# Local attention layers: band masks and maxima terms of a head's four tiles as products over the whole bank, put ahead of the score products

## The diff under test

The two mask tables become one, `bands`, of 640 columns: the first 128 hold the band without the window before, and then the band follows four times. In `scores_of_pair` each quarter now starts its bank with one mask product (512 columns, or 448 for the second half), adds one `neg_sel` product of the same columns, and then adds the four score products. In `maxima_of_pair` each quarter starts with one mask product of 512 columns, and the four score products are added. A pair's scores had 50 products and have 26; a pair's maxima had 32 and have 20. The waits stand where they stood. One load of `bands` takes the place of two loads of the mask tables.

```diff
--- before.py
+++ after.py
@@ -90,8 +90,7 @@
 
     r, t = np.arange(P)[:, None] % WINDOW, np.arange(2 * WINDOW)[None, :]
     band = np.where((t >= r) & (t <= r + WINDOW), 0, MASKED)
-    c["mask_k"] = band.astype(bf)
-    c["mask_q"] = np.stack([np.where(t >= WINDOW, band, MASKED), band], 1).astype(bf)
+    c["bands"] = np.concatenate([np.where(t >= WINDOW, band, MASKED)] + [band] * TILES, 1).astype(bf)
     neg = np.zeros((2, 64, CHUNKS, 64))
     for n in range(CHUNKS):
         neg[:, 2 * n:2 * n + 2, n] = -1
@@ -951,7 +950,7 @@
                   ((66, 1), (66, 2), (66, 2), (66, 2)), ((67, 0), (67, 1), (67, 2), (68, 1)), ((68, 2), (69, 0), (69, 1), (69, 2)),
                   ((70, 0), (70, 1), (70, 2), (70, 2)), ((71, 2), (72, 0), (72, 0), (72, 1)))
 LATE_MAXIMA_AT = ((71, 0), (71, 1))
-SPARE_A, SPARE_B = 392, 64
+SPARE_A, SPARE_B = 520, 64
 
 
 def local_attention_layers(nc, io, xs):
@@ -973,7 +972,7 @@
 
         tab = ring(DEPTH, "tab", [P, 2, TILES, 2, HD_B])
         w_qkv, scales = ring(DEPTH, "w_qkv", [P, 3 * INNER]), ring(DEPTH, "scales", [P, 2, HD_B])
-        mask_k, mask_q = sb("mask_k", [P, P], BF16), sb("mask_q", [P, 2, P], BF16)
+        bands = sb("bands", [P, (TILES + 1) * P], BF16)
         neg_sel = sb("neg_sel", [P, CHUNKS, 64], BF16)
         hT = ring(2, "hT", [P, SEQ])
         sq, rot = ring(2, "sq", [P, 2 * INNER]), ring(2, "rot", [P, 2 * INNER])
@@ -1016,7 +1015,7 @@
         xa_in xa_sb fin_ps fin_sb st_sb mv_sb lnf_sb rf_sb y_sb out_stored""", "b")
 
     heads = "p (h d) -> p h d"
-    EARLY, LATE = 16 * (DEPTH * 4 + 3), 16 * DEPTH * (5 + 3 * len(HID_PARTS))
+    EARLY, LATE = 16 * (DEPTH * 4 + 2), 16 * DEPTH * (5 + 3 * len(HID_PARTS))
     ZEROED, CLEARED = 6, 4
 
     def halves(ap):
@@ -1111,7 +1110,7 @@
         sp.wait_ge(rope["pT_kept"], 16 * BATCH)
         for l in range(DEPTH):
             load_front_weights(l)
-        for dst, name in ((mask_k, "mask_k"), (mask_q, "mask_q"), (neg_sel, "neg_sel")):
+        for dst, name in ((bands, "bands"), (neg_sel, "neg_sel")):
             sp.dma_start(dst[:], io[name]).then_inc(S["early_in"], 16)
         yield
         for b in TWO:
@@ -1185,21 +1184,23 @@
             q, k, m = QT[u % 2], KT[u % 2], mT[u % 2]
             for e in TWO:
                 rows = slice(64 * e, 64 * e + 64)
-                pe.matmul(ps[64:P, S0 + e, 0:WINDOW], ident_b[rows, rows], mask_q[rows, 0, 0:WINDOW], start=True, stop=True, skip_group_check=True)
+                pe.matmul(ps[64:P, S0 + e, 0:WINDOW], ident_b[rows, rows], bands[rows, 0:WINDOW], start=True, stop=True, skip_group_check=True)
+            for e in TWO:
+                for half in TWO:
+                    rows, at = slice(64 * e, 64 * e + 64), slice(WINDOW * half, SEQ)
+                    pe.matmul(ps[64 * half:64 * half + 64, S0 + e, at], ident_b[rows, rows], bands[rows, P:P + SEQ - WINDOW * half],
+                              start=True, stop=False, skip_group_check=True)
+            for e in TWO:
+                for half in TWO:
+                    rows, at = slice(64 * e, 64 * e + 64), slice(WINDOW * half, SEQ)
+                    pe.matmul(ps[64 * half:64 * half + 64, S0 + e, at], neg_sel[rows, c, :], m[rows, at], start=False, stop=False, skip_group_check=True)
             for j in range(TILES):
-                for step in range(3):
-                    for e in TWO:
-                        for half in TWO:
-                            w, rows = 2 * j + half, slice(64 * e, 64 * e + 64)
-                            at = slice(WINDOW * w, min(WINDOW * (w + 2), SEQ))
-                            o = ps[64 * half:64 * half + 64, S0 + e, at]
-                            if step == 0:
-                                pe.matmul(o, k[rows, c, WINDOW * (w + 1):WINDOW * (w + 2)], q[rows, c, at],
-                                          start=True, stop=False, skip_group_check=True)
-                            elif step == 1:
-                                pe.matmul(o, neg_sel[rows, c, :], m[rows, at], start=False, stop=False, skip_group_check=True)
-                            else:
-                                last = pe.matmul(o, ident_b[rows, rows], mask_k[rows, 0:at.stop - at.start], start=False, stop=True, skip_group_check=True)
+                for e in TWO:
+                    for half in TWO:
+                        w, rows = 2 * j + half, slice(64 * e, 64 * e + 64)
+                        at = slice(WINDOW * w, min(WINDOW * (w + 2), SEQ))
+                        last = pe.matmul(ps[64 * half:64 * half + 64, S0 + e, at], k[rows, c, WINDOW * (w + 1):WINDOW * (w + 2)], q[rows, c, at],
+                                         start=False, stop=j == TILES - 1, skip_group_check=True)
             last.then_inc(S["sT_ps"], 1)
 
         def project_tile(n, g):
@@ -1280,17 +1281,17 @@
                 pe.wait_ge(S["QT_sb"], TILES * (u + 1))
                 pe.wait_ge(S["KT_sb"], TILES * (u + 1))
             q, k = halves(QT[u % 2][:]), halves(KT[u % 2][:])
+            for e in TWO:
+                for half in TWO:
+                    rows = slice(64 * e, 64 * e + 64)
+                    pe.matmul(ps[64 * half:64 * half + 64, first + e, :], ident_b[rows, rows], bands[rows, P * half:P * half + SEQ],
+                              start=True, stop=False, skip_group_check=True)
             for i in range(TILES):
-                for step in TWO:
-                    for e in TWO:
-                        for half in TWO:
-                            w, rows = 2 * i + half, slice(64 * e, 64 * e + 64)
-                            o = ps[64 * half:64 * half + 64, first + e, P * i:P * i + P]
-                            if step == 0:
-                                pe.matmul(o, q[rows, c, WINDOW * w:WINDOW * (w + 1)], k[rows, c, WINDOW * w:WINDOW * (w + 2)],
-                                          start=True, stop=False, skip_group_check=True)
-                            else:
-                                last = pe.matmul(o, ident_b[rows, rows], mask_q[rows, min(w, 1), :], start=False, stop=True, skip_group_check=True)
+                for e in TWO:
+                    for half in TWO:
+                        w, rows = 2 * i + half, slice(64 * e, 64 * e + 64)
+                        last = pe.matmul(ps[64 * half:64 * half + 64, first + e, P * i:P * i + P], q[rows, c, WINDOW * w:WINDOW * (w + 1)],
+                                         k[rows, c, WINDOW * w:WINDOW * (w + 2)], start=False, stop=i == TILES - 1, skip_group_check=True)
             last.then_inc(S["max_ps"], 1)
 
         def begin_last_half(h):
```

## The program it belongs to

```python
DEPTH = 2; HEADS = 8; DIM_HEAD = 64; WINDOW = 64; QK_SCALE = 8.0
def local_attention(q, k, v):
    b, h, n, d = q.shape
    w = n // WINDOW
    bq = q.reshape(b, h, w, WINDOW, d) * QK_SCALE
    ...
    bk, bv = (look_around(bk), look_around(bv))      # each window with the one before it
    ...
    sim = jnp.einsum('bhwid,bhwjd->bhwij', bq, bk)
    mask = (i < j) | (i > j + WINDOW) | (j == -1)
    sim = jnp.where(mask, -jnp.finfo(sim.dtype).max, sim)
    attn = jax.nn.softmax(sim, axis=-1)
    out = jnp.einsum('bhwij,bhwjd->bhwid', attn, bv)
    return out.reshape(b, h, n, d)
```

## Baseline

| what | before |
|---|---|
| median of 3 runs | 1285.24 us (1284.0 to 1287.99) |
| the profiled execution's own time | 1286.57 us |
| span in its profile | 1284.8 us |
| TensorE matmuls busy | 1171.9 us, 91% of the span, 15947 |
| TensorE weight loads busy | 627.2 us, 49% |
| VectorE busy | 914.6 us, 71% |
| ScalarE busy | 678.9 us, 53% |
| GpSimd busy | 563.7 us, 44% |

### One profiled run, no edit

How to read it: one execution, slowest core, us unless ns; L and a number is a source line. 1 busy time by engine, 2 the same in 40 slices (tenths; PEclk the granted TensorE clock), 3 DMA queues, 4 the chain that set the end, 5 groups by cost and what they waited for, 6 DMA issues and landing times. The chain is left out here.

```text
span 1284.8 us, 37792 instructions
## 1 busy us (share of the span) xinstructions
PE 1171.9 (91%) x15947; PEld 627.2 (49%) x15947; DVE 914.6 (71%) x1496; ACT 678.9 (53%) x1074; POOL 563.7 (44%) x644
## 2 busy tenths in 40 slices
PE   5467999999999998997999999999999999999987
PEld 3223333333333333235666656665666566666654
DVE  7898787979786665755677677666766686777534
ACT  3325657666665555644355455545554555455443
POOL 4055456363735310445544544454356436544400
PEclk9687999999999999998899999999999999999999
DMA  2432335162524343005101220122022112202200
GB/s 63 121 88 48 89 71 123 43 139 41 123 58 90 99 128 75 18 1 132 48 19 40 55 56 10 48 55 56 10 56 63 31 44 56 56 10 56 56 27 17
DMA packets 61075, 77.74 MB, mean 61 GB/s; under 512 B 9154, under 2 KB 46828, under 8 KB 59884
## 3 DMA queue, kind: packets, MB, share of 16 engines
q1 hardware_dynamic: 60908, 75.33, 24.3%
HBM read 40.21 MB, written 19.92 MB: 47 GB/s over the span
## 5 line engine op out<-in xcount | busy, mean ns | idle before, releaser
L1872 POOL TENSOR_TENSOR b_W<-b_W,b_rot 128x512 f32<-128x512 f32 x128 | 160.6, 1273 | 271.5 <-DVE b_rot L1771 271.4
L748 ACT ACTIVATE a_E<-ps 128x768 f32<-128x768 f32 (+1 forms) x192 | 168.9, 880 | 134.9 <-PE ps L425 132.3
L603 DVE TENSOR_REDUCE a_mN<-ps 128x2 f32<-128x256 f32 (+3 forms) x256 | 202.6, 818 | 52.6 <-PE ps L399 52.1
L439 PE MATMUL ps<-a_E,a_v 128*36 128x512 f32 (+3 forms) x1024 | 178.9, 449 | 16.2 <-DVE a_Ot L623 8.7
L1234 PE MATMUL ps<-b_w_qkv,b_hT 128*128 128x512 f32 x384 | 186.5, 617 | 1.1 <-DVE b_v L1708 0.9
L1770 DVE TENSOR_TENSOR b_W<-ps,b_tab 128x512 f32<-128x512 f32 x128 | 87.9, 687 | 122.2 <-ACT b_sq L1529 122.1
L1519 ACT ACTIVATE b_E<-ps 128x512 f32<-128x512 f32 x128 | 69.5, 594 | 159.8 <-PE ps L1202 159.7
L1826 POOL TENSOR_TENSOR b_W<-b_W,b_rn 128x512 f32<-128x512 f32 x128 | 129.9, 1042 | 1.9
L393 PE MATMUL ps<-a_k,a_q 48*64 48x128 bf16 (+3 forms) x1024 | 79.1, 309 | 26.3 <-DMA a_k<-split_rows 16.7
L439 PEld LDWEIGHTS ps<-a_E,a_v 128*36 128x36 f32 x1024 | 45.7, 113 | 114.9 <-issue 64.0
L1234 PEld LDWEIGHTS ps<-b_w_qkv,b_hT 128*128 128x128 f32 x384 | 67.5, 191 | 69.6 <-issue 64.1
(11 more groups left out here) (241 smaller groups left out, 2556.7 us busy)
## 6 DMA issues: line engine op xcount, KB each, us to landing
a_Pq<-kept_probs SPq DMA_DIRECT2D x128, 72.0 KB
b_v_even<-b_v SPq DMA_DIRECT2D x16, 520.0 KB, 5.1
b_v_even<-b_v SPq DMA_DIRECT2D x16, 390.0 KB, 6.2
split_rows<-a_s SPq DMA_DIRECT2D x16, 384.0 KB, 2.6
a_q<-split_rows SPq DMA_DIRECT2D x32, 192.0 KB, 4.4
a_k<-split_rows SPq DMA_DIRECT2D x32, 192.0 KB, 5.3
split_rows<-a_s SPq DMA_DIRECT2D x16, 256.0 KB, 2.1
b_xT<-xs SPq DMA_DIRECT2D x16, 256.0 KB, 2.9
```

The costliest lines, as they stand in the source:

```text
L439: last = pe.matmul(ps[64 * e:64 * e + NODES * AUG, PV, P * j:SEQ], v2[:, j, at:at + NODES * AUG], E[g % 2][:, e, E_OFF[j]:E_OFF[j] + E_COL ...
L603: dve.tensor_reduce(mN[G_ % 2][:, i, 2 * pp:2 * pp + 2], ps[:, first:first + 2, off:off + P * i + P], AX_X, ALU.max).then_inc(S["max_sb"], 1)
L748: act.activation(E[g % 2][:, :, CHUNK_OFF[c]:CHUNK_OFF[c] + n], ps[:, S0:S0 + 2, 0:n], ACT.Exp, scale=SCALE_A).then_inc(S["E_sb"], 1)
L1872: pool.tensor_tensor(w, w, r, ALU.add).then_inc(S["add_sb"], 1)
```

## A guess before measuring

The prediction took TensorE to bound the local stage. It put 2 us on the scores and 0.8 us on the maxima, some returned as waits, so 2 us off 1285.2: 1283.2 us, range 1278.5 to 1286.6.

## Measured

The kernel needs nearly the same time, 0.26% less.

The changed kernel takes 1281.66 us (median of 20 runs, 1278.56 to 1284.59) against 1284.24 us of the kernel before (median of 20 runs). The ratio is 0.9974, 95% interval 0.9967 to 0.998, about 3.3 us less. It is taken over all runs and not from the two medians, which are 2.6 us apart. The profiled execution took 1282.19 us, with a span of 1280.4 us.

A forecast was written before the change was run, and what follows sets the result against it.

The forecast's parts named there:

- within 0.3%: Whole kernel: the class of a time within 0.3% of the kernel before, given a chance of 0.66.
- TensorE as the bound: Local stage: TensorE, busy 198.42 of 200 us at full granted clock, sets the time; what it loses mostly leaves the end.
- Columns are paid, not products: Scores and maxima: four quarters run side by side; four old mask steps cost 0.22 us, one new step 0.22 us.
- The short step's excess as the only gain: Scores: a short step costs some 3 ns over its columns; eight for two long ones save about 0.03 us a pair.
- The maxima: Maxima blocks: four short steps become one, saving about 0.01 to 0.015 us each, 0.8 us over 64 pairs.
- A gain given back as waits: Maxima: some gain returns as waits for banks that VectorE empties; 2 us in all is taken off.
- Long products that run two at a time: Scores and maxima: three long steps a pair cost 0.22 us more each, 42 us, about 1327 us; slower by over 0.3%: 0.08.
- The faster case: Scores and maxima: each of 12 short steps gives 10 ns where instructions queue, 8 us, 1277.5 us; faster by over 0.3%: 0.26.

## Afterwards

### Why the prediction held, and where a step of it was too small

The kernel went from 1284.24 to 1281.66 us, ratio 0.9974 (0.9967 to 0.998), about 3.3 us less by the ratio and 2.6 us by the medians. The prediction was 1283.2 us, 2 us less than the 1285.2 us measured then, in a range of 1278.5 to 1286.6, with "within 0.3%" as the likeliest class. Direction, range and class came out, though the interval of the ratio reaches just past 0.3%. Of the 1.5 us between 1283.2 and 1281.66 us, 1.0 us is the kernel before, whose median of 20 runs is 1284.24 us. What makes up the gain did not come out as the prediction had it: it had no term for the order of the products, and that its total came near is in part luck.

**The main cause.** More than half of the gain comes from the order, not from the length or number of the products. Each block of scores begins with two small bfloat16 products of 64 columns. Before the change a float32 product came behind them; now it is a bfloat16 mask product. With that alone changed, tile by tile and with 50 products as before, a block fell from 1.488 to 1.458 us and the kernel's ratio was 0.9988. With all masks and maxima terms ahead, but in products of 128 columns, the block took 1.450 us and the ratio was 0.9985. With the long products as well it is 1.433 us and 0.9974. So, of the 0.055 us that a block lost:

| part of the change | a block, us | over 64 blocks, us |
|---|---|---|
| a mask product instead of a float32 one ahead in each tile | 0.030 | 1.9 |
| masks and maxima terms together, float32 steps in a row | 0.008 | 0.5 |
| products of 512 and 448 columns for those of 128 | 0.017 | 1.1 |
| sum | 0.055 | 3.5 |

The maxima give the rest: the slot that holds four blocks of them lost 0.085 us, 0.029 more than its scores explain, 0.5 us over 16 units. Taken alone a block of maxima lost 5 to 7 ns (two in a row 1.032 to 1.021 us, one 0.578 to 0.571), 0.3 to 0.5 us over 64; the kernels whose maxima kept their short products also lost 7 to 9 ns in that slot beyond their scores. The sum is about 4.0 us of TensorE's time, of which 3.5 us shows between the first and the last block of scores and 3.3 us in the timed ratio.

**Where the 0.030 us lie.** These are start times in the traces, in nanoseconds. Before the change, the second pass of the block's first float32 product started 160 ns after the first one, in the two quarters that have no small product ahead; inside a block two passes of one quarter start 109 to 112 ns apart, where 128 columns at 2.4 GHz, taken twice, are 107 ns. In the changed kernel the block's first mask product of 512 columns is followed after 240 ns by the next product of its quarter, 27 ns over its columns. So a block pays at its start in either order, 53 ns with a float32 product and 27 ns with a mask. A block of maxima before the change began with a bfloat16 score product and paid 32 ns (85 ns to the next step), so the dear start goes with float32 and not with score products as such. That it is a weight load with nothing to hide behind would fit the load records, 129 ns for the first float32 loads of the block and 103 ns for bfloat16 ones, 26 ns apart as the two starts are; it was not isolated, as no run changed only the loads.

**TensorE as the bound: right.** The prediction took TensorE for the bound of the local stage. It was busy for 198.42 of 200 us there at full granted clock before and after. With one more long mask step in each block of scores, 0.2155 us of TensorE's time, the kernel was about 13.0 us slower (11 to 15) where 13.8 us were added. The three slots of a unit without maxima became 0.056 us shorter each, as much as their block.

**Columns are paid, not products: right.** The prediction read from four products of 128 columns every 0.055 us, and of 512 columns every 0.22 us, that the quarters run side by side. With the mask made twice in long products a block grew by 0.2155 us, one step of 512 columns. Fewer and longer products, 2304 of 15947 matmuls gone, saved 1.1 us in the scores and 0.3 to 0.5 us in the maxima. The Trainium skill, page "TensorE: Matmul & The Clock Gate", section "Wait — 56ns, not 53.3ns?", gives an excess of about 2.5 ns on each product's columns at the full clock, 55.6 ns for 128 columns and 215.7 ns for 512. The trace agrees: inside a block a step of 128 columns is followed after 56 ns, and the long maxima term after 216 ns, and that holds for a step of four quarters as for one product. By these figures eight short steps less two long ones are worth 8 x 2.5 - 2 x 2.5 = 15 ns, an estimate by that page; 17 ns were measured.

**The short step's excess as the only gain: the step that was mis-sized.** The prediction called the excess of a short step over its columns "what is left", some 3 ns, and put a pair's scores at 0.03 us less. By its own 3 ns eight short steps for two long ones give 0.018 to 0.024 us, so the 0.03 was rounded up. The length is worth 0.017 us, and the order, for which it had no term, 0.038 us; together 0.055. The sign of the order's term stood in the trace of the kernel before, though the prediction read the second tile alone: the first tile's float32 step took 0.27 us to the next step (823.02 to 823.29) and the second tile's 0.22 us (823.40 to 823.62).

**The maxima: about half the size.** Put at 0.010 to 0.015 us a block, 0.8 us in all; measured 0.005 to 0.007 us a block, at most 0.5 us. In the second of two blocks in a row the long mask step took 215 ns, and the four short ones took 54 to 56 ns each before, some 220 ns; a score step took 57 to 61 ns to the next step in either order. By the prediction's own 3 ns, four short steps for one long one are 9 to 12 ns.

**A gain given back as waits: not with the maxima, but at the end of the stage.** The prediction added up 2.8 us and struck off 0.8 us, since the maxima wait for banks that VectorE empties. The slot with the maxima lost the most of all, 0.085 us. What is missing from the 4.0 us lies at the ends of the stage: the 49 slots in the middle became 3.14 us shorter, as their blocks say, while the first six gave 0.09 us where 0.37 were due, and the last eight 0.27 where 0.48 were. Among the last, three blocks of scores are followed by a product that waits for VectorE's values (`b_On`), and with that wait they take the same in both kernels (2.330, 2.245 and 3.030 us before, 2.330, 2.243 and 3.029 after): there the gain does come back as a wait, though not with the maxima, where the prediction expected it. At the start of the stage TensorE was not busy all the time and not at full clock (10.49 of 12 us and a granted clock of 0.73 from 616 to 628 us before the change, 10.26 us and 0.86 after), and one slot of the first unit grew from 7.086 to 7.287 us; what moved there is open.

**The two far cases.** Long products that run two at a time would have cost 42 us. With the mask made twice in long products a block grew by 0.2155 us and not by twice that, so they run four at a time. The faster case, down to 1277.5 us, was a short step that gives 10 ns when it goes, because its instructions queue: with the mask in products of 64 columns a step of four took 31 to 32 ns, 27 of them columns, and two long steps in place of eight short ones took 17 ns off a block of scores and not 60 to 80.

### What to carry to other kernels

Where TensorE runs four quarters side by side, as here, count the columns of one quarter and 2 to 3 ns for each step of 128 columns; merging short products of the same columns gave no more than that here. Then look at the first step of every block: put a cheap bfloat16 product ahead of a float32 one, which here gave nearly twice what the merging gave (0.030 against 0.017 us a block). When sums are merged in one bank, let one product start each quarter of it: the three kernels here in which products started parts of a bank while other sums in it were open did not compute the reference's result.

### What the runs showed of the hardware that was not expected

- The first long step behind a change from the full array to quarters is dearer in float32: 53 ns over its columns for a float32 score product, 32 ns for a bfloat16 score product (maxima before the change), 27 ns for a bfloat16 mask product of 128 or 512 columns.
- Four bfloat16 products of 64 columns in four quarters take 31 to 32 ns, about 8 ns each; the excess over the columns was 5 ns, more than the 2 to 3 ns with 128 columns.
- The change from quarters to the full array costs about 0.09 us. Before the change the full-width projection started 146 ns after the block's last quarter product, 128 columns in bfloat16 (53 ns); after it, 199 ns after the last float32 pass of 128 columns (107 ns at the distance of passes inside a block). That is 92 to 93 ns over the columns in both.
